# Two graph layers on one core: where a turn's transposes stand between score halves, which tiles stand before two waits around the feed-forward, and who builds the last key stack

## The chip, the cores and the metric

The kernel runs on one core of a Trainium2 chip. The metric is the device time of one execution in microseconds. All arithmetic is fp32 or fp32 split in two parts. TensorE is called PE below, its weight loads PEld, VectorE DVE, ScalarE ACT, GpSimd POOL, and SyncE (whose queue only issues transfers) SP.

## The reference

For each of B=8 graphs with N=1024 nodes and D=384 features, two layers run one after the other.

```python
# layer 0: 8 heads of 48, a transformer block
scores = q @ k.T * dh**-0.5 + adj            # adj is added as a bias
x1 = rmsnorm(x + softmax(scores) @ v @ wo + bo)
x2 = rmsnorm(x1 + silu(x1 @ w1 + b1) @ w2 + b2)   # w1: 384x1536
x  = layernorm(x + x2)
# layer 1: 12 heads of 32
scores = where(adj > 0, q @ k.T / sqrt(32) + beta * adj, -9e15)
x  = layernorm(x + softmax(scores) @ v)
```

## The kernel before

One loop over the 8 graphs; every engine has its own program, written out by hand in the order in which it runs, and semaphores tie them together. A graph takes about 544 us. In it PE goes through: projections of layer 0, its attention, the output projection (`ao` tiles), the feed-forward, projections of layer 1, its attention.

**Attention of layer 0.** A step is one head for 128 query rows. Heads are taken in pairs; heads of a pair lie in partitions 0 to 63 and 64 to 127. `pair_scores` (L1251) makes the scores of a pair in two halves `c` of 512 keys, six products each, into PSUM banks 0 to 3. DVE adds the bias and takes the maximum (L1123, one instruction for a head), ACT takes the exponential (L1005). `turn_step` (L1282) transposes the probabilities of one step, ACT (L997, L1000) and DVE (L1137) copy them out, and every second step L1369 multiplies them with V, into bank 7. Every fourth step is a *turn*: ACT copies what four heads gave out of bank 7 (L978, tile OT), `turn_rows` (L1265) transposes it back into bank 7, first for partitions 0 to 63 (j=0, it waits for `ot_evac`), then for 64 to 127 (j=1, it waits for `ob_half`), and DVE scales the result into O (L1103), which frees bank 7 for L1369 (`norm_done`). On DVE the scaling stands ahead of the maxima of the pair that was scored in the same step. There are 16 turns in a graph; 14 of them come in a step that also scores a pair (the turns of steps 5, 9, ..., 57), the last two have no scores beside them. In the loop of L1329 the turn's half stands ahead of the score half of the same `c`.

**Around the feed-forward.** PE makes `ao` tiles 0 to 7 (128 rows each, nine products, L1172 to L1174 with `wos`) and, after tile 0, the twelve transposes that turn the second half of O (L691, units k=3 to 5). ACT and DVE split what these give into a high and a low part (`hi_tr` L960, `lo_tr` L588), and DVE adds the residual to each tile (L643) and makes `x1` of it (L556, L637) as soon as ACT's square and POOL's root are there. The transposes for the feed-forward (L691 again) wait for `x1` of tile 3. The feed-forward goes over 24 hidden units (`HU`); `hidden(k)` makes one, ACT and DVE put it into `hT` (L655 is the last step of a unit, it raises `h_lo`), and `result(k, tiles)` adds its share to four row tiles. The last four units (`LAST`) are added tile by tile at the end, after three transposed units of layer 1 (`project(b, 1, n)`, L1197), behind one wait for the last unit's `h_lo`.

**Stacks of layer 1.** A head of layer 1 has 32 features, and its split product q_hi k_hi + q_hi k_lo + q_lo k_hi is one product over 96 rows: a stack in `arena` holds three parts of 32 rows. Of the key stack these are hi at row 0, hi again at row 32 and lo at row 64. Parts at rows 0 and 64 are moved by DMA (`copy_stacks`, L454; SP and POOL share them, `HELPED` decides which takes which), and the part at row 32 is a copy by an engine (`shift_unit`, L464: DVE for keys, ACT for queries). The unit of the last four heads, tile m=2, is staged in `stg` (queries) and O (keys). Before its first transfer each queue waits until the middle tile (heads 4 to 7) has been moved, since that one is staged in the stack columns of heads 10 and 11. PE waits for the last tile's parts ahead of the scores of head 8, and ACT and DVE before they copy out step 4, which overwrites `stg`.

```python
for n in range(KT if l else NEXT, PROJ - LATE[l]):      # DVE, L1076
    lo_unit(dve, b, l, n)
    if l == 1 and UNITS[1][n] in SHIFTS:
        ...
        shift_unit(dve.tensor_copy, 2 * sm + 1)
```

## Time and profile before

| | |
|---|---|
| median of three runs | 4392.68 us (4391.96 to 4393.85) |
| the profiled execution's own time | 4385.77 us |
| its span, first to last instruction | 4383.9 us |
| granted TensorE clock, mean | 0.998 |
| busy: PE, PEld | 98%, 86% |
| busy: DVE, ACT, POOL | 69%, 71%, 27% |

"Busy" counts an instruction from its start to a modelled end; a matmul overlaps the next one, so idle time of PE is less than the time in which it could have started another. The rows shown are of the fifth graph; the eight graphs run alike.

### The profile page before, as it was taken

What the parts mean: (1) busy time and instruction counts of PE and PEld (TensorE: products, weight loads), DVE (VectorE), ACT (ScalarE), POOL (GpSimd) and SP (SyncE); (2) the same over time, 40 slices, a digit from 0 to 9 for tenths busy, and PEclk for the clock granted to TensorE, in tenths of its full rate; (3) what the DMA queues carried; (4) which work ended last, traced back from release to release, by engine and by line L of the source; (5) the groups of instructions that cost most, each with busy time, mean ns of one, the idle gap of its engine ahead of it and who ended that gap; (6) DMA issues with size and microseconds to landing.
All of it is one profiled execution on the core that took longest, in us unless ns stands there. A gap on an engine that the chain in (4) does not pass through costs nothing.

```text
span 4383.9 us, 132374 instructions
## 1 busy us (share of the span) xinstructions
PE 4290.7 (98%) x48414; PEld 3770.2 (86%) x48414; DVE 3017.6 (69%) x5638; ACT 3118.7 (71%) x5770; POOL 1179.9 (27%) x1227
## 2 busy tenths in 40 slices
PE   8999999999999999999999999999999999999999
PEld 7888888888888888888888888888888888888887
DVE  5648966489564895648956489564886648866498
ACT  5837968379683896738967389673896739867398
POOL 5324310244102431024310243102431024301243
PEclk9999999999999999999999999999999999999999
DMA  6423122131221312203123031230312303113031
GB/s 206 171 81 89 43 72 75 69 89 47 73 90 50 95 40 73 110 31 94 41 72 123 22 91 52 60 134 18 86 59 57 134 15 83 63 53 134 21 80 61
DMA packets 107234, 334.99 MB, mean 76 GB/s; under 512 B 20336, under 2 KB 38896, under 8 KB 103152
## 3 DMA queue, kind: packets, MB, share of 16 engines
q1 hardware_dynamic: 93600, 284.82, 20.3%
q0 software_dynamic: 13008, 41.71, 3.5%
q8 instruction: 407, 6.67, 0.6%
q14 instruction: 219, 1.79, 0.1%
HBM read 233.26 MB, written 30.28 MB: 60 GB/s over the span
## 4 chain that ended last, share of the span: by engine, by line
PE 52%; issue 36%; POOL 7%; DVE 2%; SPq 1%; DMA 1%; ACT 1%; POOLq 0%; DVEq 0%; ACTq 0%
PE ps L1323 16%; PE ps L1369 11%; PE ps L1231 8%; PE ps L1172 4%; PE ps L1174 4%; PE ps L1173 4%; PE ps L1251 2%; POOL stat L582 2%; PE ps L1282 2%; SPq L454 1%; POOL O L866 1%; POOL X L851 1%; POOL X L862 1%; POOL stat L580 1%; DMA arena<-arena 1%
## 5 line engine op out<-in xcount | busy, mean ns | idle before, releaser
L1123 DVE CUSTOM_DVE_ANT_0 T<-ps,A 128x1024 f32<-128x1024 f32 x1184 | 1413.0, 1220 | 262.8 <-PE ps L1251 262.0
L1005 ACT ACTIVATE T<-T,nmax 128x1024 f32<-128x1024 f32 x1264 | 1458.5, 1158 | 68.1 <-DVE nmax L1123 68.1
L997 ACT COPY PT<-ps 128x512 f32<-128x512 f32 x1280 | 745.1, 583 | 225.1 <-PE ps L1282 146.2
L1369 PE MATMUL ps<-PT,V 128*48 128x128 f32 (+1 forms) x20480 | 875.5, 274 | 0.0
L1369 PEld LDWEIGHTS ps<-PT,V 128*48 128x48 f32 (+1 forms) x20480 | 758.6, 115 | 84.5 <-issue 67.8
L1323 PE MATMUL ps<-ident,T 128*128 128x128 f32 x6016 | 792.5, 275 | 8.0 <-ACT PT L997 7.0
L1323 PEld LDWEIGHTS ps<-ident,T 128*128 128x128 f32 x6016 | 687.0, 140 | 125.0 <-issue 40.6
L580 POOL TENSOR_TENSOR stat<-stat,small 128x1 f32<-128x1 f32 x256 | 68.8, 269 | 2337.8 <-ACT V L1013 1719.0
L1137 DVE COPY PT<-ps 128x512 f32<-128x512 f32 x832 | 571.5, 687 | 115.5 <-PE ps L1323 110.9
L1231 PE MATMUL ps<-arena 96*128 96x512 f32 x1536 | 547.4, 437 | 15.3 <-DVE nmax L1123 15.0
L1251 PE MATMUL ps<-arena 48*128 48x512 f32 x3072 | 440.8, 409 | 0.3
L1029 ACT ACTIVATE V<-ps,small 128x512 f32<-128x512 f32 x192 | 132.3, 689 | 396.3 <-PE ps L1174 395.6
L655 DVE TENSOR_TENSOR hT<-V,hT 128x512 fp32r<-128x512 f32 x192 | 143.7, 749 | 391.4 <-ACT hT L1036 391.0
L1282 PEld LDWEIGHTS ps<-ident,T 64*128 64x128 f32 x8192 | 339.7, 139 | 78.7 <-issue 57.2
L1282 PE MATMUL ps<-ident,T 64*128 64x64 f32 x8192 | 372.5, 225 | 6.9 <-issue 5.8
L1251 PEld LDWEIGHTS ps<-arena 48*128 48x128 f32 x3072 | 297.1, 186 | 43.4 <-issue 3.7
L1172 PE MATMUL ps<-arena,hT 128*128 128x384 f32 x768 | 261.1, 340 | 6.7 <-DVE hT L655 6.7
L1000 ACT COPY PT<-ps 128x512 f32<-128x512 f32 x448 | 266.8, 596 | 0.3 <-PE ps L1323 0.3
L1174 PE MATMUL ps<-arena,hT 128*128 128x384 f32 x768 | 258.7, 337 | 0.0
L1173 PE MATMUL ps<-arena,hT 128*128 128x384 f32 x768 | 257.9, 336 | 0.0
L1231 PEld LDWEIGHTS ps<-arena 96*128 96x128 f32 x1536 | 232.8, 191 | 23.3 <-DVE nmax L1123 14.2
L1005 ACT ACTIVATION_READ_ACCUMULATOR T<-T,nmax 128x1 f32 x1264 | 248.4, 197 | 0.0
(132 smaller groups left out, 6799.0 us busy)
## 6 DMA issues: line engine op xcount, KB each, us to landing
arena<-split_ff SPq DMA_DIRECT2D x96, 768.0 KB, 15.1
A<-in_adj SPq DMA_DIRECT2D x120, 512.0 KB, 3.6
wqk<-split_qk SPq DMA_DIRECT2D x96, 384.0 KB, 5.0
wv<-split_v SPq DMA_DIRECT2D x16, 1152.0 KB, 7.1
X<-in_x SPq DMA_DIRECT2D x72, 192.0 KB, 3.5
arena<-stg SPq DMA_DIRECT2D x208, 64.0 KB, 2.4
out<-O SPq DMA_DIRECT2D x64, 192.0 KB, 1.9
arena<-arena SPq DMA_DIRECT2D x80, 128.0 KB, 4.6
```

The lines of the kernel that those rows point to most:

```text
L997: nc.scalar.copy(*pt_half(l, i, 0)).then_inc(pt_evacA, 1)
L1005: nc.scalar.activation(t_slot(l, s), t_slot(l, s), ACT.Exp, bias=nmax[:, t, h:h + 1], scale=-1.0, accum_out=rsum[:, t, h:h + 1]).then_inc( ...
L1123: nc.vector.tensor_tensor_reduce(t_slot(l, s).rearrange("p (a n) -> p a n", a=2), ps[:, 2 * (s % 2):2 * (s % 2) + 2, :], adj_rows(l, t).re ...
L1137: nc.vector.tensor_copy(*pt_half(l, i, 1)).then_inc(pt_evacB[0], 1)
L1172: pe.matmul(dst, a_hi, b_hi, start=first, stop=False)
L1173: pe.matmul(dst, a_hi, b_lo, start=False, stop=False)
L1174: return pe.matmul(dst, a_lo, b_hi, start=False, stop=last)
L1231: mm = pe.matmul(ps[:, 2 * (s % 2) + c, :], stack(0, h)[:, t * P:(t + 1) * P], stack(1, h)[:, sl], start=True, stop=True)
L1251: mm = pe.matmul(ps[:, 2 * j + c, :], half_rows(0, qp, h + j)[:, t * P:(t + 1) * P], half_rows(1, kp, h + j)[:, sl], start=(p == 0), stop= ...
L1282: mm = pe.transpose(ps[:, t_bank(i, j), k * 64:(k + 1) * 64], t_slot(0, i)[at, k * P:(k + 1) * P], ident[at, at])
L1323: mm = pe.transpose(ps[:, t_bank(i, part), k * P:(k + 1) * P], t_slot(l, i)[:, kk * P:(kk + 1) * P], ident[:])
L1369: mm = pe.matmul(ps[j * vc:j * vc + HD[l], 7, at:at + P], V[:, k, v_cols(l, s2 % HEADS[l])], PT[:, pt_slot(s2), k, :], start=(k == 0), sto ...
```

## The change

Five edits.

1. The last key unit is no longer shifted by DVE. Its part at row 32 becomes four more DMA moves, so this unit has twelve instead of eight (seven on SP, five on POOL, instead of five and three). DVE loses the four copies and the waits ahead of them.
2. The wait of both queues for the middle tile now stands ahead of the first move into the columns of heads 10 and 11; moves of heads 8 and 9 go out before it.
3. In a turn the score half stands ahead of the turn's half for each `c`.
4. The transposes of units 3 to 5 come after `ao` tile 1 instead of tile 0; ACT squares tile 0 and DVE adds tile 0 ahead of splitting them. Banks are dealt out anew (`tr_bank`, `ao_bank`).
5. At the end of the feed-forward PE waits for the last but one unit, adds unit 20 to tiles 0 and 1, and waits for the last unit only ahead of its own first product.

```diff
+SHIFTED = (KT, KT - 1)
...
                 for part, row in STACK_ROWS[is_k] + (((0, SHIFTED_TO[1]),) if (m, is_k) == (KT - 1, 1) else ()):
...
@@ copy_stacks
-            if l == 1 and m == KT - 1 and parts == (0,):
-
-                for queue in range(2):
-                    wait_alone(eng, stacked[queue][3 + is_k], b * staged(1, KT - 1, 3 + is_k, queue) + staged(1, 1, 3 + is_k, queue))
-                wait_alone(eng, shifted[is_k], b * KT + 2)
+            freed = False
             for row, n, part, col, at, c, queue in stack_dmas(l, m, is_k):
                 if queue == mine and part in parts and (c == chunk or not halved(l, m)):
+                    if l == 1 and m == KT - 1 and parts == (0,) and col >= stack_col(is_k, HEADS[1] - 2) and not freed:
+
+                        for q in range(2):
+                            wait_alone(eng, stacked[q][3 + is_k], b * staged(1, KT - 1, 3 + is_k, q) + staged(1, 1, 3 + is_k, q))
+                        wait_alone(eng, shifted[is_k], b * SHIFTED[is_k] + 2)
+                        freed = True
@@ feed_forward (DVE)
-            for k in range(KT, NC * KT):
-                lo_tr(dve, b, k)
-
...
+                if t == 0:
+                    for k in range(KT, NC * KT):
+                        lo_tr(dve, b, k)
@@
-                return k
-            return (7, 0, 1)[k % KT] if k < NC * KT + KT else 7
+                return 7 if k == KT else k
+            return (3, 0, 1)[k % KT] if k < NC * KT + KT else 7
...
-            return (6 + t) % 8
+            return (6, 3, 0, 1, 2, 7, 4, 5)[t]
@@ DVE, layer 1
-                        if l == 1 and UNITS[1][n] in SHIFTS:
+                        if l == 1 and SHIFTS.get(UNITS[1][n], KT) < SHIFTED[1]:
...
-                            if sm == KT - 1:
-
-                                wait_stacks(dve, b, 1, 1, 1)
-                                dve.wait_ge(shifted[1], b * KT + 2)
@@ PE, layer 0
                             for c in range(NC):
+                                if s < n and s % 2 == 0:
+                                    pair_scores(b, s, c)
                                 if g is not None:
                                     turn_rows(b, g, c)
-                                if s < n and s % 2 == 0:
-                                    pair_scores(b, s, c)
@@
-                            if t == 0:
+                            if t == 1:
                                 last_banks_read()
@@ end of the feed-forward
-                        pe.wait_ge(h_lo, b * HU + HU)
+                        pe.wait_ge(h_lo, b * HU + HU - 1)
+                        result(HU - LAST, range(2))
                         for j in range(TPC):
-                            for k in range(HU - LAST, HU):
+                            for k in range(HU - LAST + (j < 2), HU):
+                                if k == HU - 1 and j == 0:
+                                    pe.wait_ge(h_lo, b * HU + HU)
                                 result(k, [j])
```

PE's program at a turn that has scores beside it (the first of a graph), before. "ident,OT" rows are the turn's transposes, "arena" rows the scores:

```order
L1282 MATMUL ps<-ident,T 128x64 x15
L414 ISA
L1265 MATMUL ps<-ident,OT 128x64 [waits ot_evac]
L1265 MATMUL ps<-ident,OT 128x64
L1240 REGISTER_ALU
L1251 MATMUL ps<-arena 128x512 [waits sum_ready]
L1251 MATMUL ps<-arena 128x512 x5
L414 REGISTER_ALU
L1265 MATMUL ps<-ident,OT 128x64 [waits ob_half]
L1265 MATMUL ps<-ident,OT 128x64
L1251 MATMUL ps<-arena 128x512 x6
```

And the changed kernel's, at the same place:

```order
L1283 MATMUL ps<-ident,T 128x64 x15
L1241 REGISTER_ALU
L1252 MATMUL ps<-arena 128x512 [waits sum_ready]
L1252 MATMUL ps<-arena 128x512 x5
L415 ISA
L1266 MATMUL ps<-ident,OT 128x64 [waits ot_evac]
L1266 MATMUL ps<-ident,OT 128x64
L1252 MATMUL ps<-arena 128x512 x6
L415 REGISTER_ALU
L1266 MATMUL ps<-ident,OT 128x64 [waits ob_half]
L1266 MATMUL ps<-ident,OT 128x64
```

The first six score products now come ahead of the first pair of transposes, and the second pair comes after all twelve.

DVE's program at the start of the feed-forward, before; `xT` rows are the low parts of units 3 to 5, `O<-ps,X` rows the residual of tiles 0 to 2:

```order
L587 REGISTER_ALU [waits consts_in]
L588 TENSOR_TENSOR xT<-ps,xT 128x512 [waits tr_hi]
L587 REGISTER_ALU
L588 TENSOR_TENSOR xT<-ps,xT 128x512 [waits tr_hi]
L587 REGISTER_ALU
L588 TENSOR_TENSOR xT<-ps,xT 128x512 [waits tr_hi]
L641 ISA
L643 TENSOR_TENSOR O<-ps,X 128x384 [waits ao_ready,xbo_ready]
L641 REGISTER_ALU
L643 TENSOR_TENSOR O<-ps,X 128x384 [waits ao_ready,xbo_ready]
```

And in the changed kernel:

```order
L641 ISA [waits consts_in]
L643 TENSOR_TENSOR O<-ps,X 128x384 [waits ao_ready,xbo_ready]
L590 REGISTER_ALU
L591 TENSOR_TENSOR xT<-ps,xT 128x512 [waits tr_hi]
L590 REGISTER_ALU
L591 TENSOR_TENSOR xT<-ps,xT 128x512 [waits tr_hi]
L590 REGISTER_ALU
L591 TENSOR_TENSOR xT<-ps,xT 128x512 [waits tr_hi]
L641 REGISTER_ALU
L643 TENSOR_TENSOR O<-ps,X 128x384 [waits ao_ready,xbo_ready]
```

The residual of tile 0 moved ahead of the low parts; that of tile 1 still stands behind them.

SP's queue at the last unit, keys only (source O), before:

```order
L414 REGISTER_ALU [waits shifted_q]
L454 DMA arena<-stg 32x1024 [waits proj_hi]
L454 DMA arena<-stg 32x1024
L414 REGISTER_ALU
L454 DMA arena<-stg 32x1024 [waits proj_done]
L454 DMA arena<-stg 32x1024 x2
L414 REGISTER_ALU [waits stacked_mid_k_sync,stacked_mid_k_gpsimd,shifted_k]
L454 DMA arena<-O 32x1024 [waits proj_hi]
L454 DMA arena<-O 32x1024
L414 REGISTER_ALU
L454 DMA arena<-O 32x1024 [waits proj_done]
L454 DMA arena<-O 32x1024 x2
```

And in the changed kernel:

```order
L415 REGISTER_ALU
L457 DMA arena<-O 32x1024 [waits proj_hi]
L457 DMA arena<-O 32x1024 x2
L415 REGISTER_ALU [waits stacked_mid_k_sync,stacked_mid_k_gpsimd]
L457 DMA arena<-O 32x1024 [waits shifted_k]
L457 DMA arena<-O 32x1024
L415 REGISTER_ALU
L457 DMA arena<-O 32x1024 [waits proj_done]
L457 DMA arena<-O 32x1024
```

Three moves go out ahead of the waits for the middle tile, and there are seven on this queue instead of five.

## Rows read from the trace of the kernel before

**Rows 1.** Turn transposes, whole span: busy us, mean ns | idle before, releasers.

```profile
L1265 PE MATMUL ps<-ident,OT 64*128 64x64 f32 x512 | 75.3, 227 | 16.7 <-ACT OT L978 5.1 <-PE ps L1265 0.6
...
L1265 PEld LDWEIGHTS ps<-ident,OT 64*128 64x128 f32 x512 | 59.0, 137 | 33.3 <-issue 33.3
```

**Rows 2.** Timeline of one turn in the first layer's attention: start, duration, engine.

```profile
2257.25 0.71 PE L1282 MATMUL ps<-ident,T 64*128 64x64 f32 x16
...
2257.55 0.35 ACT L978 COPY OT<-ps 128x256 f32<-128x256 f32 x1
...
2258.05 0.31 PE L1265 MATMUL ps<-ident,OT 64*128 64x64 f32 x2
...
2258.18 1.19 PE L1251 MATMUL ps<-arena 48*128 48x512 f32 x7
...
2258.98 0.28 PE L1265 MATMUL ps<-ident,OT 64*128 64x64 f32 x2
...
2259.37 0.36 DVE L1103 TENSOR_TENSOR O<-ps,rsum 128x192 f32<-128x192 f32 x1 [1.17 <-PE ps L1265]
...
2260.02 1.22 DVE L1123 CUSTOM_DVE_ANT_0 T<-ps,A 128x1024 f32<-128x1024 f32 x1 [0.29 <-PE ps L1251]
...
2260.43 1.96 PE L1369 MATMUL ps<-PT,V 128*48 128x128 f32 x32
...
2262.32 0.71 PE L1282 MATMUL ps<-ident,T 64*128 64x64 f32 x16
...
2262.84 1.63 PE L1251 MATMUL ps<-arena 48*128 48x512 f32 x12
```

**Rows 3.** Timeline of the feed-forward's end.

```profile
2500.07 0.69 DVE L655 TENSOR_TENSOR hT<-V,hT 128x512 fp32r<-128x512 f32 x1 [3.10 <-ACT hT L1036]
...
2500.55 1.47 PE L1197 MATMUL ps<-ident,X 128*128 128x128 f32 x12
...
2502.11 0.69 DVE L655 TENSOR_TENSOR hT<-V,hT 128x512 fp32r<-128x512 f32 x1 [1.35 <-ACT hT L1036]
...
2502.86 0.44 PE L1172 MATMUL ps<-arena,hT 128*128 128x384 f32 x1 [0.84 <-DVE hT L655]
```

**Rows 4.** Timeline of the feed-forward's start, TensorE and VectorE.

```profile
2392.41 1.47 PE L691 MATMUL ps<-ident,O 128*128 128x128 f32 x12
...
2393.64 0.42 PE L1172 MATMUL ps<-wos,xT 128*128 128x384 f32 x1
...
2393.66 1.89 DVE L588 TENSOR_TENSOR xT<-ps,xT 128x512 fp32r<-128x512 f32 x3 [2.39 <-ACT xT L960]
...
2395.47 1.01 DVE L643 TENSOR_TENSOR O<-ps,X 128x384 f32<-128x384 f32 x2
...
2397.60 0.62 DVE L556 SCALAR_TENSOR_TENSOR O<-O,stat,rowsc 128x384 f32<-128x384 f32 x1
```

**Rows 5.** Timeline from the second layer's projections into its scores.

```profile
2548.10 2.78 DVE L464 CAST arena<-O 32x1024 fp32r<-32x1024 f32 x4 [1.36 <-DMA arena<-arena]
...
2549.56 1.28 ACT L1005 ACT_TABLE_LOAD   x1
...
2552.64 1.15 ACT L1005 ACTIVATE PT<-PT,nmax 128x1024 f32<-128x1024 f32 x1 [1.79 <-DVE nmax L1123]
...
2564.31 0.71 PE L1231 MATMUL ps<-arena 96*128 96x512 f32 x2
```

**Rows 6.** Stretch: length, busy PE, PEld, DVE, ACT, POOL, clock, DMA share, GB/s.

```profile
2543.00:2557.00 14.00, 12.36 (x60) 10.34 (x60) 12.53 (x20) 10.99 (x14) 9.36 (x8) 0.92 1.05 220
```

**Rows 7.** POOL's stack copies in that stretch: duration min/median/max in ns, first and last start.

```profile
L454 POOL DMA_DIRECT2D arena<-stg x3: 489/489/492, 2545.7 to 2546.8; - x3
...
L454 POOL DMA_DIRECT2D arena<-O x3: 704/709/767, 2548.8 to 2550.3; - x3
```

**Rows 8.** SP's last two stack copies, same columns.

```profile
L454 SPq DMA_DIRECT2D arena<-O x2: 592/948/1303, 2551.3 to 2552.7; - x2
...
DMA to landing us min/median/max: 7.1/7.2/7.4
```

10 lines of the change are left out of this document (6 added, 4 removed).

## The prediction

> **What bounds the kernel now.** I read the page's busy shares first: PE 98%, nothing else above 71%, and the timeline shows PE's instructions end to end nearly everywhere. So the kernel is PE's stream, and a change can only take out places where PE could not start its next instruction, or add some. Then I went through those places in the timeline of one graph, comparing start with start, since busy time hides them. Each edit has one such place.
>
> In a turn PE stands still ahead of the first transposes. In the step without a turn the scores start 0.52 us after the step's transposes do (2262.32 to 2262.84); in the turn the OT transposes start 0.80 us after (2257.25 to 2258.05) [rows 2]. The 0.28 us between is a wait for ACT: its copy into OT runs from 2257.55 to 2257.90, and PE starts 0.15 us later [rows 2]. The groups say how large that is in all: idle ahead of L1265 is 16.7 us on the matmul row, 33.3 us on the weight-load row, put down to "issue" [rows 1]. I take the second, because starts are what PE loses, and 112 turns (14 in each of 8 graphs) times 0.28 is 31.4 us, close to it.
>
> The Trainium skill (Trainium Kernel Development and Optimization, Performance Expectations) says the same of such rows: matmul busy time is a bad measure since matmuls are pipelined, weight-load busy time a good one. Whoever goes by matmul idle time would price this edit at no more than 16.7 us, by the page's rule at up to 33.3 us.
>
> At the feed-forward's end PE has transposed three units from 2500.55 and then waits for the last hidden unit, which DVE ends at 2502.80; it goes on at 2502.86 [rows 3]. At the feed-forward's start DVE is the late engine [rows 4]. At the start of layer 1's attention DVE copies the last key unit's shifted parts from 2548.10 to 2550.88, held 1.36 us by a DMA, so the first exponential comes at 2552.64 [rows 5].
>
> **Edit 3, the turn.** Nothing is added. The first score half now runs while ACT finishes OT. It needs the previous pair's maxima; a plain pair today starts 0.38 us after its maxima can be done (two of 1.22 us from 2260.02, so 2262.46, against 2262.84), and a turn's pair follows maxima with no scaling ahead of them, so the room is no smaller. Gain 0.28 us. More is possible: the first transposes cost 0.13 us by themselves (2258.05 to 2258.18), and they use partitions 0 to 63 only, so among score products of both halves of the array they may cost nothing: upper bound 0.41 us. Less is possible too, since what becomes late is the *second* pair of transposes and with it DVE's scaling. Today it starts 0.39 us after the second transposes (2258.98 to 2259.37), 1.19 us after the scores. In the new order the second pair comes after all twelve products, whose row is 1.63 us long to its modelled end; a matmul starts before the one ahead of it ends, so I put the pair at 1.47 (1.4 to 1.6). Then scaling starts at 1.86 and ends at 2.22 (0.36 us), two maxima of 1.22 end at 4.66, and with a release of 0.15 us the next scores start 4.8 us after these. PE's own path between the two is 4.66 us today (2258.18 to 2262.84) [rows 2]. So the vector engine comes level with PE, and may keep 0.15 us; L1369, today 2.25 us after the scores, would wait for bank 7 until 2.37. Both eat into the part above 0.28. I take 0.28, range 0.10 to 0.41: **minus 31.4 us** (11 to 46).
>
> **Edit 5, the feed-forward's end.** After twelve transposes PE can start a product 1.23 us after the first of them (2392.41 to 2393.64 [rows 4]), so at 2501.78 instead of 2502.86: 1.08 us. The unit for which it now waits there, the last but one, is done at 2500.76 (2500.07 and 0.69 us [rows 3]), before the transposes end. The last unit (2502.80) is now needed after twelve products, about 12 times 0.17 us, so at 2503.9: covered by 1.1 us. Tile 0 ends after 15 products instead of 12, tile 1 after 24 as before, so DVE's tail moves forward with PE. 8 times 1.08 is **minus 8.6 us** (7 to 9).
>
> **Edit 4, the feed-forward's start.** The transposes of units 3 to 5 start at 2392.41 with no wait ahead: there is nothing here for the tile put in front to cover. Moved behind tile 1 they start nine products later, 1.56 us, and so do ACT's split and DVE's low parts, from 2393.66 to 2395.22. Today these end at 2395.55 (1.89 us), the next starts 0.08 us before that, and `x1` of tile 0 starts at 2397.60, behind tile 2 [rows 4]. New: the low parts end at 2397.11, tiles 1 and 2 start 0.08 us before that and take 1.01 us less the same 0.08, so `x1` starts at about 2397.97, 0.37 us later. Tile 0's own residual sits in DVE's former idle time. From there DVE has no gap until the transposes for which PE already waits, so 0.37 us goes to PE: **plus 3.0 us** (0 to 4).
>
> **Edits 1 and 2, the last key unit.** DVE loses 2.78 us of copies and the 1.36 us wait, and its first maximum could come some 4 us earlier; ACT then holds the start, its table load ending at 2549.56 + 1.28 = 2550.84, so the first exponential is 1.8 us earlier than 2552.64 [rows 5]. PE's waits behind it shrink by at least that until step 8, whose scores start at 2564.31 [rows 5] and need every part of the last unit. There the new cost falls due: four more moves of 128 KB. The DMA engines are full in this stretch (share 1.05, 220 GB/s [rows 6]), so each costs 0.60 us, and that edit 2 issues some parts sooner buys nothing; it is costed at nothing because the backlog, not the queue, sets the landing. The last part was issued at 2552.7 and landed 7.1 us later, 2559.8 [rows 8]; four more make 2562.2. With 0.1 us of release head 8 starts at 2562.3 instead of 2564.31: 2.0 us. The two bounds, 1.8 from ACT and 2.0 from DMA, lie together. POOL issues two moves more, about 1.4 us, ahead of its mask for tile 1, which is first needed at head 12, so hidden. If a move costs 0.8 us the gain is 1.2; if landings come sooner it is 3: **minus 16 us** (6 to 24).
>
> POOL's moves take 0.49 us to issue, but 0.71 us while DVE makes those copies [rows 7]. The Trainium skill (SBUF — State Buffer, 🔬 SBUF: two separate sides) has a rule for that: a DVE copy of fp32 from SBUF to SBUF locks GpSimd out of a shared port, so that it can't write descriptors. By that rule taking the copies away would free POOL's transfers as well. With full engines I give it nothing; were the last landing set by POOL's issues, five of them at 0.22 us less are 1.1 us, a gain of 3.1 instead of 2.0 us in a graph.
>
> **The sum.** 31.4 + 8.6 + 16 - 3 = 53 us. The profiled execution took 4385.77 us (2 us of it outside its span) and would take 4333; it is 6.9 us faster than the median of the runs, 4392.68, from which I get **4340 us**.
>
> **Rivals.**
> - *DVE binds the turns.* The scaling comes later than I put it (first transposes delaying both halves), and each turn saves only 0.10 us: 11 instead of 31 us, 4360. For it: the two paths are level already. Against: PE has 0.38 us of slack after plain steps.
> - *The start gives nothing.* Landings slip until head 8 starts when it did: 4356. It takes 2.1 us more, moves at 1.1 us each. Against: 220 GB/s held for 14 us.
> - *POOL's landings come sooner*, by the lock above: 3.1 us a graph, 4331.
> - *The turn's edit does nothing*, since the wait only moves to the second transposes: 4371. Against: ACT's copy ends 0.7 us before they are due in the new order.
> - *Slower.* One mechanism: DVE's scaling, now ahead of the maxima and behind the last score product, holds the next scores so long that a turn takes more than before. To cancel the other 21.6 us a turn must be 0.19 us longer than today, the scaling starting about 0.8 us later than I put it; at 0.3 us longer, 4405. Nothing in the rows delays it that much.
>
> **Chances.** Forecast 0.55 (its own range 4322 to 4352), DVE in the turns 0.18, start gives nothing 0.08, POOL sooner 0.09, turn does nothing 0.05, slower 0.05. The range 4314 to 4368 holds the first four and leaves the last two out, with the bounds of the turn on the low side. What a measurement can tell from no change here is 0.2%, 9 us: faster 0.92, within 0.03, slower 0.05.
>
> **What would show it.** In the changed trace: scores 0.52 us after the transposes in a turn, idle of L1265's weight loads below 8 us; DVE's scaling some 1.9 us after the scores and then L1123 with little wait; the product after L1197 starting 1.23 us after it; L556 of tile 0 about 0.4 us later relative to the first `ao` tile; the first exponential right behind the table load, and a wait for DMA at head 8 or at the copy of step 4. I am wrong if PE waits for DVE's maxima in the turns, or if the last landing moves by more than 4 us.

## The result: 31 us less, where 53 were forecast

| kernel | median us | runs, lowest to highest | ratio to before (95%) |
|---|---|---|---|
| before | 4392.32 | 4388.16 to 4393.85 (4) | |
| changed | 4361.55 | 4359.68 to 4365.2 (4) | 0.9932 (0.9915 to 0.995) |

The changed kernel is faster, by 31 us or 0.7%; the forecast was 4340. The profiled execution took 4359.68 us (span 4357.9, granted clock 0.999) against 4385.77.

To see where the time went I set both traces side by side: PE runs the same 6048 products and transposes in every graph, so the start of the same instruction can be compared from stretch to stretch, start to start. The sums are over the eight graphs, in us, changed minus before. The two profiled executions lie 26 us apart and not 31, as that of before was faster than the median of its runs.

| stretch of PE's program | forecast | measured |
|---|---|---|
| up to the first turn step | 0 | -0.5 |
| attention of layer 0, up to its last two turns | -31.4 | **-15.8** |
| output tiles up to the first result product (edit 4) | +3.0 | +3.3 |
| on to layer 1's projections (edit 5) | -8.6 | -8.7 |
| projections of layer 1, up to just behind head 8's first scores (edits 1, 2) | -16.0 | -14.4 |
| rest of layer 1's attention | 0 | **+8.8** |
| all | -53 | -27.3 |

Two lines miss, and they are of about one size: the turns gave half, and 8.8 us came back in a stretch that the change does not touch.

**The profile after.** Line numbers have moved by one to three (L1265 is L1266 now, L1282 L1283, L1369 L1370, L588 L591, L464 L467, L1005 L1008). First the busy shares of the page, then the group of the turn transposes, with the columns of [rows 1].

```profile
PE 4267.4 (98%) x48414; PEld 3748.7 (86%) x48414; DVE 3002.9 (69%) x5606; ACT 3113.8 (71%) x5770; POOL 1187.3 (27%) x1243
```

```profile
L1266 PE MATMUL ps<-ident,OT 64*128 64x64 f32 x512 | 72.6, 221 | 8.1 <-ACT OT L981 5.1 <-PE ps L1266 0.5
...
L1266 PEld LDWEIGHTS ps<-ident,OT 64*128 64x128 f32 x512 | 67.7, 137 | 32.8 <-issue 12.5
```

The shares are as they were. The two idle columns are worth a look: the matmul row fell from 16.7 to 8.1 us, the weight-load row hardly, from 33.3 to 32.8. I had named "below 8 us" as the sign of success, and it did not come, though the wait it stood for is gone beside the scores (of the 8.1 us on the matmul row, 5.1 are the wait for ACT in turns without scores, as before). What the 32.8 us are made of is not shown: 12.5 of them are put down to "issue", and the starts, below, show no wait of that size. My reading is that a weight load between score products waits for its place in PE's order.

Now one turn in the timeline of the fifth graph (start, duration), beside [rows 2].

```profile
2247.44 0.71 PE L1283 MATMUL ps<-ident,T 64*128 64x64 f32 x16
...
2247.73 0.35 ACT L981 COPY OT<-ps 128x256 f32<-128x256 f32 x1
...
2247.96 0.94 PE L1252 MATMUL ps<-arena 48*128 48x512 f32 x6
...
2248.74 0.22 PE L1266 MATMUL ps<-ident,OT 64*128 64x64 f32 x1
...
2249.43 0.28 PE L1266 MATMUL ps<-ident,OT 64*128 64x64 f32 x2
...
2249.61 0.71 PE L1283 MATMUL ps<-ident,T 64*128 64x64 f32 x16
...
2249.95 0.36 DVE L1103 TENSOR_TENSOR O<-ps,rsum 128x192 f32<-128x192 f32 x1 [1.57 <-PE ps L1266]
...
2250.23 1.22 DVE L1123 CUSTOM_DVE_ANT_0 T<-ps,A 128x1024 f32<-128x1024 f32 x1
...
2250.45 1.96 PE L1370 MATMUL ps<-PT,V 128*48 128x128 f32 x32
...
2252.34 0.71 PE L1283 MATMUL ps<-ident,T 64*128 64x64 f32 x16
```

Step by step, with the forecast in brackets: the scores start 0.52 us after the step's transposes, 2247.44 to 2247.96 (0.52). The second pair of turn transposes starts 1.47 us after the scores (1.47). DVE's scaling starts 1.99 us after the scores (1.86) and ends at 2.35 (2.22). The products into bank 7 start at 2250.45, 0.14 us after the scaling's end and 2.49 us after the scores (2.37); before it was 2.25 [rows 2]. So 0.41 us was won ahead of the scores (0.93 before from the step's transposes to them) and 0.24 lost behind them. The next transposes come 1.89 us after the products, as they did. A whole turn step, from products to products, went from 5.060 to 4.900 us (medians of 112), a plain one stayed at 4.467. The mean of the turn steps fell by 0.157 us, 17.5 us for 112; 1.7 us went to plain steps, nearly all of it (1.5) in one place: one plain step in each graph takes 4.65 us instead of 4.47. It is explained below, with the 8.8 us.

The end and the start of the feed-forward (beside [rows 3, 4]).

```profile
2488.80 0.69 DVE L658 TENSOR_TENSOR hT<-V,hT 128x512 fp32r<-128x512 f32 x1 [3.10 <-ACT hT L1040]
...
2489.28 1.47 PE L1197 MATMUL ps<-ident,X 128*128 128x128 f32 x12
...
2490.50 0.42 PE L1172 MATMUL ps<-arena,hT 128*128 128x384 f32 x1
...
2490.84 0.69 DVE L658 TENSOR_TENSOR hT<-V,hT 128x512 fp32r<-128x512 f32 x1 [1.35 <-ACT hT L1040]
```

```profile
2380.99 0.56 DVE L643 TENSOR_TENSOR O<-ps,X 128x384 f32<-128x384 f32 x1 [1.42 <-PE ps L1174]
...
2382.28 1.47 PE L694 MATMUL ps<-ident,O 128*128 128x128 f32 x12
...
2383.51 0.42 PE L1172 MATMUL ps<-wos,xT 128*128 128x384 f32 x1
...
2383.54 1.89 DVE L591 TENSOR_TENSOR xT<-ps,xT 128x512 fp32r<-128x512 f32 x3 [1.99 <-ACT xT L963]
...
2385.34 1.01 DVE L643 TENSOR_TENSOR O<-ps,X 128x384 f32<-128x384 f32 x2
...
2386.27 0.61 DVE L559 SCALAR_TENSOR_TENSOR O<-O,stat,rowsc 128x384 f32<-128x384 f32 x1
```

The product starts 1.22 us after the transposes (1.23), and the last hidden unit (2491.53) is not waited for. At the start, `x1` of tile 0 (L559, 2386.27) starts 7.24 us after PE's first output product (2379.03 in the timeline); before it was 6.86 (2390.74 to the 2397.60 of [rows 4]). So it comes 0.38 us later, as forecast (0.37).

The start of layer 1's attention, beside [rows 5 to 8]: the first exponential, head 8's scores, the moves of the last key unit (POOL's four and SP's seven that fall in this stretch), the last three of SP with their time to landing, and the stretch as a whole.

```profile
2536.73 1.28 ACT L1008 ACT_TABLE_LOAD   x1
...
2538.03 1.15 ACT L1008 ACTIVATE PT<-PT,nmax 128x1024 f32<-128x1024 f32 x1
```

```profile
2548.27 0.72 PE L1232 MATMUL ps<-arena 96*128 96x512 f32 x2
```

```profile
L457 POOL DMA_DIRECT2D arena<-O x4: 489/489/489, 2536.3 to 2537.8; - x4
...
L457 SPq DMA_DIRECT2D arena<-O x7: 508/590/1282, 2536.8 to 2542.6; - x7
```

```profile
L457 SPq DMA_DIRECT2D arena<-O x3: 518/580/590, 2541.1 to 2542.6; - x3
...
DMA to landing us min/median/max: 5.3/5.5/5.7
```

```profile
2528.00:2542.00 14.00, 13.35 (x71) 11.98 (x70) 12.78 (x22) 13.83 (x17) 7.45 (x9) 1.00 1.05 224
```

The table load ends at 2538.01 and the exponential starts at 2538.03, so ACT holds the start, as forecast. The last move was issued at 2542.6 and landed some 5.5 us later, about 2548.1, and head 8's scores start at 2548.27. But PE was not held for it in this graph: they start 0.03 us behind the product ahead, as in every graph before the change. Over the eight graphs, from the start of the product ahead to that of head 8's first, it is 3.9 us in all (0.03 to 1.36), 0.2 before; PE is held there in five graphs, and in the first, fifth and seventh not. In those three the last landing is 0.1 to 0.3 us ahead of PE's own arrival. The waits of PE for a transfer, of the whole trace (total us, times, longest):

```profile
PE ps L1232 <- DMA arena<-O: 2.5, 4, 1.1
PE ps L1172 <- DMA wqk<-split_qk: 2.5, 4, 0.8
```

The second line is a wait that no edit touches, for the weights of layer 1's projections. It lies in the same stretch of the table, and it differs from run to run (1.3 us before, 4.4 in e1_turn). Start to start, the projections took 2.4 us more than before, and from layer 1's first scores to behind head 8's it is 16.8 us less: 20.5 won up to head 8, 3.7 given back at it. The DMA engines are as full as they were (1.05, 224 GB/s; 1.05 and 220 in [rows 6]). POOL issues a move in 0.489 us; in [rows 7] it took 0.704 while DVE made the copies. So the trace agrees with the Trainium skill's rule that such a DVE copy locks GpSimd out of a shared port (SBUF — State Buffer, 🔬 SBUF: two separate sides), as far as longer issues go, and the landings came no sooner for it: from layer 1's first scores to behind head 8's 2.1 us a graph were won, not the 3.1 of that rival.

**Where the 8.8 us went.** In layer 1's attention PE waits 0.36 us at two places in every graph. Here is the first of the fifth graph.

```profile
2598.51 0.69 DVE L1137 COPY PT<-ps 128x512 f32<-128x512 f32 x1 [0.31 <-PE ps L1324]
...
2599.49 1.23 DVE L1123 CUSTOM_DVE_ANT_0 T<-ps,A 128x1024 f32<-128x1024 f32 x1 [0.29 <-PE ps L1324]
...
2602.71 0.73 PE L1232 MATMUL ps<-arena 96*128 96x512 f32 x2
```

DVE's maximum at 2599.49 stands idle for 0.29 us ahead, and the view puts that down to a PE transpose. But the semaphore for which DVE waits had been there at 2598.97, in the records of DVE's sequencer; in the kernel before such a maximum starts 0.15 us after it, here 0.51. Nothing is left that it could have waited for. PE pays one step later, at 2602.71. All 16 cases (two in each graph) are the same two instructions, and the second stands exactly 128 recorded DVE instructions behind the first. The change had made DVE's loop 6 instructions shorter, 1580 instead of 1586. That gave the theory to test: the pause belongs to the place in the code and not to the data.

The long plain step in layer 0 has the same pause, which the traces show. It comes behind a turn, of which these are the scaling and the first maximum behind it:

```profile
2306.16 0.36 DVE L1103 TENSOR_TENSOR O<-ps,rsum 128x192 f32<-128x192 f32 x1 [1.56 <-PE ps L1266]
...
2306.80 1.22 DVE L1123 CUSTOM_DVE_ANT_0 T<-ps,A 128x1024 f32<-128x1024 f32 x1 [0.28 <-PE ps L1283]
```

From scaling to maximum it is 0.64 us, in the turn above 0.28 (2249.95 to 2250.23). The instruction of DVE's sequencer right behind the scaling comes 0.40 us after it here and 0.04 us in e5_ahead6, and it stands 768 instructions, six times 128, ahead of the late maximum at 2599.49. The Trainium skill (Perfetto Trace Analysis, "Summary: the profiler window per engine type") says that decoding stays outside the window that is reported for DVE. The trace agrees in so far as the 0.36 us shows up as idle time and makes no instruction longer.

The 16 late maxima are not all of the 8.8 us. Counted at the two scores behind them, PE loses 5.7 us. Another 1.7 us lies in the third graph alone, further on:

```profile
1554.17 2.65 DVE L579 TENSOR_SCALAR O<-O,stat 128x384 f32<-128x384 f32 x1
...
1554.23 2.37 POOL L895 TENSOR_TENSOR A<-A,maskt 128x1024 f32<-128x1024 f32 x1
```

Of 64 such DVE instructions 63 take 0.4 to 1.3 us (median 0.53); this one ends at 1556.8, 0.2 us behind POOL's, and PE's next transposes wait for DVE. It is seen once more, in e2_mid (2.64 us, eighth graph), and in no other run. The rest, 0.2 to 0.3 us in each of five graphs, lies at the same place. Whether the pauses bring this about, by moving DVE against POOL, is not shown: e4_stack and e6_pad128 have all 16 late maxima and not the long instruction.

### The profile page after: what moved, and what is told of

It reads as the page before. It is cut to its first block, busy times and chain, and to the rows that moved or that the text cites. A ratio compares the mean times of both kernels' runs of the same rounds, so it can differ in the third digit from the quotient of the medians.

```text
span 4357.9 us, 132381 instructions
## 1 busy us (share of the span) xinstructions
PE 4267.4 (98%) x48414; PEld 3748.7 (86%) x48414; DVE 3002.9 (69%) x5606; ACT 3113.8 (71%) x5770; POOL 1187.3 (27%) x1243
## 4 chain that ended last, share of the span: by engine, by line
PE 65%; issue 25%; POOL 5%; DVE 2%; SPq 1%; DMA 1%; ACT 1%; DVEq 0%; POOLq 0%; ACTq 0%
PE ps L1324 15%; PE ps L1370 14%; PE ps L1232 8%; PE ps L1172 6%; PE ps L1174 6%; PE ps L1173 6%; PE ps L1252 4%; PE ps L1283 4%; POOL stat L585 1%; SPq L457 1%; DMA arena<-O 1%; POOL O L869 1%; POOL X L854 1%; POOL X L865 1%; POOL stat L583 1%
## 5 line engine op out<-in xcount | busy, mean ns | idle before, releaser
L1123 DVE CUSTOM_DVE_ANT_0 T<-ps,A 128x1024 f32<-128x1024 f32 x1184 | 1412.7, 1219 | 210.2 <-PE ps L1252 201.0
L1008 ACT ACTIVATE T<-T,nmax 128x1024 f32<-128x1024 f32 x1264 | 1458.5, 1158 | 115.7 <-DVE nmax L1123 115.7
L1370 PE MATMUL ps<-PT,V 128*48 128x128 f32 (+1 forms) x20480 | 875.7, 274 | 13.9 <-issue 0.4
L1370 PEld LDWEIGHTS ps<-PT,V 128*48 128x48 f32 (+1 forms) x20480 | 761.9, 115 | 103.4 <-issue 86.6
L1283 PEld LDWEIGHTS ps<-ident,T 64*128 64x128 f32 x8192 | 309.3, 139 | 74.3 <-issue 57.2
L1283 PE MATMUL ps<-ident,T 64*128 64x64 f32 x8192 | 358.4, 227 | 6.9 <-issue 5.8
L1008 ACT ACTIVATION_READ_ACCUMULATOR T<-T,nmax 128x1 f32 x1264 | 248.7, 197 | 0.0
```

The source lines that it names most:

```text
L1008: nc.scalar.activation(t_slot(l, s), t_slot(l, s), ACT.Exp, bias=nmax[:, t, h:h + 1], scale=-1.0, accum_out=rsum[:, t, h:h + 1]).then_inc( ...
L1123: nc.vector.tensor_tensor_reduce(t_slot(l, s).rearrange("p (a n) -> p a n", a=2), ps[:, 2 * (s % 2):2 * (s % 2) + 2, :], adj_rows(l, t).re ...
L1283: mm = pe.transpose(ps[:, t_bank(i, j), k * 64:(k + 1) * 64], t_slot(0, i)[at, k * P:(k + 1) * P], ident[at, at])
L1370: mm = pe.matmul(ps[j * vc:j * vc + HD[l], 7, at:at + P], V[:, k, v_cols(l, s2 % HEADS[l])], PT[:, pt_slot(s2), k, :], start=(k == 0), sto ...
```

## Experiments

Ten kernels, each beside the kernel before on the same chip; the medians of before were 4390.58 (e1 to e4), 4390.21 (e5 to e8) and 4390.59 us (e9, e10). The changed kernel's 4361.55 stands beside 4392.32 and was not run again with them, so differences to it are uncertain by some 2 us; where they are small, I go by the stretches of the traces.

| kernel | median us | lowest to highest (runs) | ratio (95%) | late maxima |
|---|---|---|---|---|
| e1_turn | 4375.66 | 4373.78 to 4380.92 (6) | 0.997 (0.9958 to 0.9982) | 0 |
| e2_mid | 4337.11 | 4333.69 to 4339.7 (4) | 0.988 (0.9865 to 0.9896) | 16 |
| e3_pad | 4354.95 | 4352.75 to 4358.22 (5) | 0.9922 (0.9908 to 0.9936) | 0 |
| e4_stack | 4381.64 | 4378.67 to 4387.14 (11) | 0.9982 (0.9973 to 0.9991) | 16 |
| e5_ahead6 | 4349.31 | one run | | 0 |
| e6_pad128 | 4435.29 | one run | | 16 |
| e7_best | 4319.03 | 4318.02 to 4325.04 (5) | 0.9842 (0.9828 to 0.9855) | 0 |
| e8_held | 4354.14 | 4350.59 to 4357.47 (5) | 0.9919 (0.9905 to 0.9932) | 0 |
| e9_early | 4326.46 | 4323.93 to 4328.77 (4) | 0.9853 (0.9836 to 0.9869) | 0 |
| e10_close | 4346.99 | 4342.24 to 4348.43 (4) | 0.9895 (0.9878 to 0.9911) | 0 |

"Late maxima" counts L1123 in layer 1 that starts over 0.06 us later than its semaphore (plus 0.15 us) and its engine allow; the changed kernel has 16, the kernel before none.

### The turn alone

```diff
@@ the kernel before
                             for c in range(NC):
+                                if s < n and s % 2 == 0:
+                                    pair_scores(b, s, c)
                                 if g is not None:
                                     turn_rows(b, g, c)
-                                if s < n and s % 2 == 0:
-                                    pair_scores(b, s, c)
```

> The kernel before with edit 3 alone (in a turn the score half stands ahead of the turn's half). The theory from the two traces: a turn saves 0.14 to 0.16 us and not 0.28, because the products behind it now wait until the scaling has given bank 7 free. That is 16 us of the 31 that edit 3 was to save: about 4376 against 4392 (ratio 0.9964). In the trace the product row starts 0.15 us after the end of the scaling in each turn. Rival A: the turn saves its 0.28 us and the missing microseconds come from an interplay with the other edits: 4361, ratio 0.993. Rival B: the edit is worth nothing alone: 4392. The attention of layer 1 should not change: its 8.8 us of new waits belong to edits 1 and 2.

Measured: 4375.66, 15 us less than before. In the trace 14.9 us of it are in layer 0's attention, a turn step takes 4.901 us, and layer 1's attention has not changed (+0.1). Its start took 3.3 us more in this trace: PE waits 4.4 us in all for the weights of layer 1's projections, 1.3 in the trace of before. Rivals A and B are out: the turns alone gave half, and the 8.8 us are not theirs.

### The turn's halves spread among the products

```diff
@@ the changed kernel
-            def pair_scores(b, s, c):
+            def pair_scores(b, s, c, between={}):
...
                     for j in range(2):
+                        if 6 * c + 2 * p + j in between:
+                            turn_rows(b, *between[6 * c + 2 * p + j])
                         mm = pe.matmul(ps[:, 2 * j + c, :], half_rows(0, qp, h + j)[:, t * P:(t + 1) * P],
...
-                                if s < n and s % 2 == 0:
-                                    pair_scores(b, s, c)
-                                if g is not None:
+                                beside = s < n and s % 2 == 0
+                                if beside:
+                                    pair_scores(b, s, c, {4: (g, 0), 8: (g, 1)} if g is not None else {})
+                                elif g is not None:
                                     turn_rows(b, g, c)
```

> The changed kernel, with the turn's two halves spread among the twelve products of the scores: the first after four of them, the second after eight (changed kernel: after six and after twelve). Nothing else differs and no work is added. Theory: the changed kernel loses 0.18 to 0.25 us in each of the 112 turns because DVE's scaling starts too late for the products that write bank 7. Four products are 0.49 us, so the scaling ends 0.49 us earlier and the products start as in a plain step: 20 to 28 us less than the changed kernel (ratio 0.9936 to 0.9955), about 4338. Rival A: the turns lose because the vector engine is full (scaling and two maxima, one after the other), wherever the scaling stands: no change, 4361. Rival B: splitting a score half costs PE something each time (a new weight load between products of the other half of the array) of up to 0.1 us for each place: 0.2 x 112 = 22 us against the gain, no change as well, but with the scaling early in the trace.

Measured: 4337.11, 24 us less than the changed kernel; in the trace the stretch of the turns is 28.7 us shorter, and 4.5 us came back: 3.6 at the start of layer 1's attention, in waits for weights (2.2) and for head 8's parts (1.4), which differ from run to run, and 0.9 around the output tiles, in the first graph alone. The turn in the timeline:

```profile
2232.39 0.71 PE L1285 MATMUL ps<-ident,T 64*128 64x64 f32 x16
...
2232.91 0.71 PE L1254 MATMUL ps<-arena 48*128 48x512 f32 x4
...
2233.45 0.22 PE L1268 MATMUL ps<-ident,OT 64*128 64x64 f32 x1
...
2233.93 0.28 PE L1268 MATMUL ps<-ident,OT 64*128 64x64 f32 x2
...
2234.39 0.36 DVE L1103 TENSOR_TENSOR O<-ps,rsum 128x192 f32<-128x192 f32 x1 [1.05 <-PE ps L1268]
...
2234.55 0.67 PE L1285 MATMUL ps<-ident,T 64*128 64x64 f32 x16
...
2235.15 1.95 PE L1373 MATMUL ps<-PT,V 128*48 128x128 f32 x32
```

The second half of the turn (2233.93) comes 1.02 us after the scores instead of 1.47, the scaling (2234.39) 1.48 instead of 1.99, and ends at 2234.75. The step's transposes start 1.64 us after the scores, as in the changed kernel (1.65), and the products 0.60 us after those; in the changed kernel it was 0.84. So the whole gain, 0.24 us, is the wait for bank 7. A turn step takes 4.645 us. The vector engine is not full (rival A), and two more seams in the score products cost nothing that shows (rival B). From 5.060 to 4.645 is 0.415 us: the upper bound of the prediction's turn, with nothing eaten.

### Six instructions on DVE

```diff
@@ the changed kernel, DVE, layer 1
                         if l == 1 and n == PROJ - QT:
+                            for _ in range(6):
+                                dve.sem_inc(waits_passed, 1)
```

> The changed kernel with six semaphore increments added to DVE's program in layer 1, in the stretch where the change took six instructions away. They do no work. In the changed trace DVE starts a maximum 0.36 us late twice in every graph, at the same two instructions in all eight graphs, which stand 128 recorded DVE instructions apart, and with no releaser in view: its semaphore had been there 0.51 us before instead of 0.15. Theory: DVE's instruction stream pauses there at a fixed spacing in the code, and the change, which shortened the code by six instructions, moved the pause from a place where DVE was busy to one where PE waits. With six put back both waits of 0.36 us are gone in each graph: 5.8 us less than the changed kernel (ratio 0.9987), about 4356. Rival: the waits come from the earlier start of layer 1's attention, or from a buffer: the two waits stay where they are, 4361.

Measured: 4354.95, 6.6 us less than the changed kernel, by instructions that do nothing. By the times alone this would be weak, as the kernel before was 1.7 us faster here too; the traces decide. In the trace layer 1's attention is 8.6 us shorter than in the changed kernel, and within 0.2 us of the kernel before. The same place in the timeline (the lines are one further down in this kernel's file):

```profile
2597.49 0.69 DVE L1138 COPY PT<-ps 128x512 f32<-128x512 f32 x1 [0.31 <-PE ps L1325]
...
2598.11 1.22 DVE L1124 CUSTOM_DVE_ANT_0 T<-ps,A 128x1024 f32<-128x1024 f32 x1
...
2601.33 0.73 PE L1233 MATMUL ps<-arena 96*128 96x512 f32 x2
```

From the copy to the maximum it is 0.62 us here and 0.98 in the changed kernel, and the scores (2601.33) start 0.36 us earlier after it. The two maxima account for 5.7 of the 8.6 us. The rest are the waits further on, among them the 1.7 us of the third graph; they are gone here and in e5_ahead6, which fits that they follow from the pauses but does not show it.

### Edits 1 and 2 alone

```diff
@@ the kernel before, with these parts of the change
+SHIFTED = (KT, KT - 1)
...
-                for part, row in STACK_ROWS[is_k]:
+                for part, row in STACK_ROWS[is_k] + (((0, SHIFTED_TO[1]),) if (m, is_k) == (KT - 1, 1) else ()):
...
-                        if l == 1 and UNITS[1][n] in SHIFTS:
+                        if l == 1 and SHIFTS.get(UNITS[1][n], KT) < SHIFTED[1]:
```

> The kernel before with edits 1 and 2 alone (the last key unit wholly by DMA, the queues held later). From the traces: 14 us less at the start of layer 1's attention, 9 us more behind it, so 4387 against 4392 (ratio 0.9988). By the theory of the code's position: two waits of 0.36 us in each graph at the same two maxima as in the changed kernel. Rival A: the 9 us come from an interplay with the other edits (PE arrives earlier), so these edits alone give their 14 us: 4378. Rival B: the start gives nothing by itself: 4392 or more.

Measured: 4381.64, 9 us less (5 were expected). The start gives 16.2 us in this trace, the rest of layer 1's attention takes 7.0 back, with 16 late maxima at the two places of the changed kernel. So the loss comes with the shorter DVE code of these edits, and not from an interplay with the others.

### Six instructions ahead of the loop, and 128 in it

```diff
@@ e5_ahead6: the changed kernel, DVE
+            for _ in range(6):
+                dve.sem_inc(waits_passed, 1)
             with nc.Fori(0, B, engines=[dve.engine], hint_back_edge=True) as b:
@@ e6_pad128: the changed kernel, DVE, layer 1, where e3_pad has 6
+                            for _ in range(128):
+                                dve.sem_inc(waits_passed, 1)
```

> The changed kernel with six semaphore increments on DVE ahead of the loop over the graphs, outside it. Inside the loop nothing differs from the changed kernel. Theory: the pause of 0.36 us sits at a spacing of 128 instructions in DVE's code as it lies in memory, so six instructions anywhere ahead move it: the two waits of each graph are gone (layer 1's attention 8 to 9 us shorter in all, as with the six inside the loop; some 4355). Rival A: what counts is the number of instructions since the loop began, or the distance to a neighbour in layer 1: the 16 late maxima stay, 4361. Rival B: the six increments inside the loop helped because they delayed DVE ahead of layer 1's attention: the 16 late maxima stay here as well.

> The changed kernel with 128 semaphore increments on DVE at the place where six took the late maxima away. Theory of a spacing of 128 instructions: shifted by exactly one spacing, the pauses fall on the same instructions again, so the maxima are 0.36 us late at the same two steps of layer 1 in all eight graphs, though the code is longer than with six. Rival (any added instructions heal it, or a delay of DVE there does): no late maximum. The increments themselves may cost time ahead of layer 1's attention (128 of some 0.05 us are 6 us in a graph, part of it hidden), so the run's time says little; the verdict is in the trace, from the late maxima.

Measured: with six ahead of the loop the late maxima are gone (0 of 16), layer 1's attention is 8.9 us shorter, and one step in layer 0's attention, 0.187 us long too much in every graph of the changed kernel and of e1_turn, is gone as well (1.5 us). The loop itself was not touched, so neither the count from the loop's begin nor a delay of DVE is the cause. With 128 in the loop the 16 late maxima are back, at the same two steps. The lines are those of the place above.

```profile
2643.67 0.69 DVE L1138 COPY PT<-ps 128x512 f32<-128x512 f32 x1 [0.31 <-PE ps L1325]
...
2644.65 1.23 DVE L1124 CUSTOM_DVE_ANT_0 T<-ps,A 128x1024 f32<-128x1024 f32 x1 [0.29 <-PE ps L1325]
```

The copy and the maximum are 0.98 us apart again. The time of this run is no verdict: the 128 increments start 0.092 us apart (12.2 us from the first to the last, where some 0.05 us each was expected), and the start of layer 1's attention is 9.6 us longer in each graph. In each of these stretches the granted clock falls to its lower level (1.2 GHz) for 6.8 or 10.2 us. The profile's row of one instruction queue, of the changed kernel and then of this one (packets, MB):

```profile
q14 instruction: 219, 1.79, 0.1%
```

```profile
q14 instruction: 228, 1.86, 0.1%
```

Nine packets more for eight graphs with 128 instructions more and 0.07 MB: about one packet of 8 KB for 128 instructions. In the changed kernel packets of this queue start 0.62 us behind both late maxima, at 2600.11 and 2630.57, and a packet follows each of the 16 by 0.61 to 0.90 us. The Trainium skill (Vector Engine (DVE) Microarchitecture Reference, 1.2 Instruction fetch and dispatch (NX sequencer)) makes an instruction 64 bytes wide, from which 128 are 8192 bytes, an estimate that the profile's rows agree with.

### Edit 2 undone

```diff
@@ the changed kernel with the six increments, copy_stacks
-                    if l == 1 and m == KT - 1 and parts == (0,) and col >= stack_col(is_k, HEADS[1] - 2) and not freed:
+                    if l == 1 and m == KT - 1 and parts == (0,) and not freed:
```

> The changed kernel with the six increments on DVE, and with edit 2 undone: both queues wait for the middle tile ahead of all moves of the last unit, as before the change; all twelve parts of the key unit still go by DMA. What the prediction said: edit 2 buys nothing because the DMA engines are full, so 4355 as the same kernel with edit 2. Rival: the parts of heads 8 and 9 land earlier with edit 2 and the queue issues earlier, so without it head 8 and the copies of step 4 wait longer: 0.5 to 1.5 us in a graph, 4359 to 4367.

Measured: 4354.14 against 4354.95 with edit 2: no difference. In the trace it is 3.4 us at head 8 in all, with edit 2 it was 3.9 in the changed kernel. Against e3_pad, which differs by edit 2 alone: counted from the end of the feed-forward, mean of eight graphs, the first move of the last key unit goes out 1.3 us later without edit 2 (37.4 against 36.1 us), and the last lands at the same time (50.2 in both). So edit 2 buys nothing that these runs can tell from zero.

### All three together

```diff
@@ beside the halves at 4 and 8 and the six increments: edit 4 undone
-                return 7 if k == KT else k
-            return (3, 0, 1)[k % KT] if k < NC * KT + KT else 7
+                return k
+            return (7, 0, 1)[k % KT] if k < NC * KT + KT else 7
...
-                            if t == 1:
+                            if t == 0:
                                 last_banks_read()
```

with ACT's and DVE's splits moved back ahead of tile 0.

> The changed kernel with three things together: the turn's halves after four and eight of the twelve score products, six increments on DVE in layer 1, and edit 4 undone (the transposes of units 3 to 5 after the first output tile again, with the old banks). Expected: the changed kernel's 4361, less 24 for the turns, less 6.5 for the code's position, less 3.3 for edit 4 (in the traces the changed kernel is 3.3 us longer there): 4327, ratio 0.985 to before. Rival: edit 4's loss is made good elsewhere, so undoing it gives nothing: 4330 to 4331. In the trace the stretch from the first output tile to the first result product should be 0.4 us shorter in each graph than in the changed kernel.

Measured: 4319.03, ratio 0.9842 to the kernel before: 71 us less, 42 less than the changed kernel. That is 8 us better than expected. Against e3_pad the trace has 28.7 us less in the turns, 3.2 less around the output tiles (0.39 to 0.41 in each graph, so edit 4 had been a loss, as forecast), and 3.7 less at the start of layer 1's attention, where the waits for weights (1.1 less) and for head 8's parts (2.7 less) scatter by up to 1.7 us in a graph.

### Where the halves must stand

```diff
@@ e9_early: e7_best
-                                    pair_scores(b, s, c, {4: (g, 0), 8: (g, 1)} if g is not None else {})
+                                    pair_scores(b, s, c, {2: (g, 0), 6: (g, 1)} if g is not None else {})
@@ e10_close: e7_best
-                                    pair_scores(b, s, c, {4: (g, 0), 8: (g, 1)} if g is not None else {})
+                                    pair_scores(b, s, c, {6: (g, 0), 8: (g, 1)} if g is not None else {})
```

> The fastest kernel so far (turn's halves after four and eight score products, six increments, edit 4 undone; 4319 us) with the halves after two and six products. Theory: what the turn needs is that its second half comes early enough for DVE's scaling and that its first comes behind ACT's copy into OT. The copy ends 0.11 us after the scores begin, and with its release of 0.15 us the first half can go 0.26 us after them; two products take 0.25 us. So nothing or some 0.02 us is lost in a turn: 4319 to 4321. Rival A: DVE gains from a scaling that is 0.25 us earlier still (the maxima follow it): 0.1 us in a turn, 4308. Rival B: PE waits for OT at the new place by 0.1 us or more: 4330 or more.

> The same kernel with the halves after six and eight products: the second stands where the fastest kernel has it, the first where the changed kernel has it, two products between them. Theory: only the place of the second half sets the start of the scaling and so of the products that write bank 7; if the second half finds the first done after two products (0.25 us), the time is the fastest kernel's 4319. Rival: the second half waits for the end of the first (two transposes and a release, in the changed trace the first half takes 0.10 us to issue) by up to 0.2 us in a turn, and PE stands still for it: up to 22 us more, 4341.

Measured: 4326.46 and 4346.99. At 2 and 6 a turn step takes 4.707 us instead of 4.640, 0.07 us more: less than rival B has, more than the 0.02 of the theory; rival A is out. The first half then goes 0.32 us after the scores, not 0.25, so ACT's copy is still waited for. At 6 and 8 the rival was right in kind, and a little more than its 22 us: 28 by the medians, of which 23.0 lie in layer 0's attention in the trace and 6.3 at the start of layer 1's, where runs scatter. A turn step takes 4.860 us, 0.22 more than at 4 and 8:

```profile
2238.79 0.94 PE L1254 MATMUL ps<-arena 48*128 48x512 f32 x6
...
2239.57 0.22 PE L1268 MATMUL ps<-ident,OT 64*128 64x64 f32 x1
...
2240.00 0.24 PE L1268 MATMUL ps<-ident,OT 64*128 64x64 f32 x1
...
2240.42 0.36 DVE L1103 TENSOR_TENSOR O<-ps,rsum 128x192 f32<-128x192 f32 x1 [1.20 <-PE ps L1268]
...
2240.58 0.74 PE L1285 MATMUL ps<-ident,T 64*128 64x64 f32 x16
...
2241.25 1.96 PE L1373 MATMUL ps<-PT,V 128*48 128x128 f32 x32
```

The second half starts 0.43 us after the first (2239.57 to 2240.00) with two products between, which are about 0.25 us; at 4 and 8 it is 0.48 us with four. The products start 2.46 us after the scores, at 4 and 8 it was 2.24. Two halves that write the same bank from different rows of the array have to be ordered by a semaphore, and its way back to PE has to be covered by other products. The Trainium skill (PSUM — Partial Sum Buffer, PSUM bank collisions raise a hardware error ⚠️) has the reason for the order: row tiles of TensorE must not be in one bank at the same time. No run here leaves the order out. What it costs is what these runs show: nothing that can be seen with four products between, some 0.2 us with two.

## Why the prediction was half right

- **The turn, -31.4 forecast, -15.8 measured.** The mechanism was right, the size of one term was off. Of the 0.41 us that PE could win I had taken 0.28, leaving 0.13 for "L1369, today 2.25 us after the scores, would wait for bank 7 until 2.37". It waited until 2.49. The step that failed is "then scaling starts at 1.86": I had taken over the 0.39 us between second transposes and scaling from [rows 2], and behind twelve products it was 0.52. So 0.24 us was lost for bank 7, as e2_mid showed by giving it back. I had named both eaters (DVE and bank 7) and taken their sum too small, since 0.12 of the 0.13 already stood in the sentence on the bank. The rival "DVE binds the turns" (4360) has the time nearest to the result, but not the cause: its price rested on DVE being full, and e2_mid gained 24 us with the same work on DVE. What it had right is that the scaling came later than I put it.
- **Layer 1's attention, 0 forecast, +8.8 measured.** This was in no term and no rival. Six instructions fewer on DVE shifted a pause of 0.36 us, once in 128 instructions, onto two maxima for which PE waits. e3_pad, e5_ahead6 and e6_pad128 show it from three sides: back by 6 instructions in the loop, back by 6 outside it, not back by 128. Of the 8.8, 5.7 are the two maxima; the other 3 come further on, 1.7 of them from one long DVE instruction beside one of POOL, and what brings those about stays open. In the trace of before no maximum is late; by the spacing the pauses must have fallen on other instructions, where nothing waited for them.
- **Edit 5, -8.6 and -8.7; edit 4, +3.0 and +3.3.** As forecast, the second shown twice, as e7_best took it back (-3.2).
- **Edits 1 and 2, -16 and -14.4.** The two bounds are in the trace as named, ACT at the first exponential and DMA at head 8, but that the sum came so near is in part luck. Up to just ahead of head 8 2.6 us was won in a graph, where 1.8 was taken from ACT's side; at head 8 0.5 us of it was given back, in five of eight graphs, and 0.3 went ahead of it, to waits for weights that are in no term. The last landing moved by 2.6 us on the mean, counted from the end of the feed-forward, where four moves of 0.60 us, 2.4, were forecast; by graph it was 0.7 to 5.6, the largest over the 4 us that I had named as a sign of being wrong, in the third graph, where PE had itself waited longest for weights. By graph the stretch changed by +1.0 to -3.7. The graph of the rows, the fifth, has the -3.7: in it the granted clock was low for 3.41 us before the change, so there the eight graphs do not run alike. Edit 2 is worth nothing, as said.
- **What was to show it.** The idle time of the turn's weight loads was a bad sign, 32.8 us where below 8 was named. I had taken it after the Trainium skill's rule on weight-load busy time (Trainium Kernel Development and Optimization, Performance Expectations). That rule is on busy time, and it was my step to carry it over to idle time; before the change the row did agree with the starts, after it it doesn't, and start to start decides. DVE's scaling came 1.99 us after the scores where 1.9 was named. A wait for DMA at head 8 came in five graphs of eight. The other signs came as named, but none of them looked at layer 1's attention behind its first heads, where the second miss lies.

With the two misses (15.6 and 8.8) taken off, the 53 us would have been 28.6; 27.3 was measured from stretch to stretch.

Open: I have not shown what the engine does in the 0.36 us. That it lies at a spacing of 128 instructions and in step with a packet of an instruction queue is shown; that DVE waits there for its instructions is only argued. The 0.187 us in layer 0 is such a pause: the trace has it six spacings ahead of the late maxima, and six instructions ahead of the loop, and not six behind that place, take it away. In e2_mid the pause is still there (0.40 us behind the scaling), but the step is not longer: the scaling comes earlier in it. Open too is what makes DVE's L579 five times as long beside POOL's instruction in two of the traces.

## What to carry to other kernels

When work is moved on one engine, follow the buffer that the moved work frees, and read the release from the new neighbours: the gain ahead of the moved piece is easy to read, the loss sits at whoever writes that buffer next. If a piece can stand among other products at no cost, try more than its two ends; here the places after four and eight of twelve products were worth 24 us more than after six and twelve. And when instructions are added or removed on an engine that sets the pace, look in the new trace for waits at the same instruction in every pass of the loop with no releaser in time; six idle instructions can be worth more than an edit.

## What the runs showed of the hardware

- DVE starts an instruction 0.36 us late at a spacing of 128 instructions of its code (late by 355 to 374 ns in 16 cases of the changed kernel). In the changed kernel it cost PE time at three places of a graph; in the kernel before none is seen. The views put it down to the engine last waited for.
- Semaphore increments on DVE, one behind the other, start 0.092 us apart: the 128 of e6_pad128 take 12.2 us in each graph, of which 9.6 us reached PE, with the lower clock in that stretch.
- A DVE instruction on 128x384 fp32 from SBUF to SBUF (L579), 0.53 us at the median, took 2.65 and 2.64 us in two cases beside a POOL instruction.
- The turn's transposes among score products cost 0.18 us in a turn (4.645 against 4.467 in a plain step), in e2_mid, where PE waits neither for OT nor for bank 7.
- In the trace of before, the granted clock fell to its lower level (1.2 GHz) for 3.41 us in the fifth and sixth graph, behind the long wait at the start of layer 1's attention. In the changed kernel, where PE waits less there, it stayed at the upper level until the end of the program; in e3_pad it fell once at this place, in the first graph, and in e6_pad128, with its longer waits, in all eight.
